# Zero stores from a buffer of their own at steps 24 to 43, all C products of the first chunk on VectorE, and side work at other steps

## What was changed

The zero rows get a buffer of their own (`zeros`), and their twenty stores go out after the row loads of steps 24 to 43. `on_pool` is false in the first chunk, so its sixteen C products are all on VectorE. `stay` loses a wait. The entries of `AT` change for many stages; the cut below shows those ahead of and in the first chunk and a sample of the later ones. The two entries ahead of step 1 of `DELTA_P` and `DU_P` name stages that return at once for chunk 0.

```diff
@@
 MOD_ORDER = (1, 0, 2, 3, 4)
+ZERO_AT = 24
...
 AT = {
-    "LNA_V": (-77.02, -33.07, 5.16, 8.24, 31.62),
-    "DELTA_P": (-56.61, 11.49, 29.327, 45.327, 60.49),
-    "DU_P": (7.653, 13.49, 29.653, 45.653, 61.49),
-    "Y_V": (15.74, 31.86, 47.82, 65.74, 79.521),
-    "LG_V": (31.74, 54.24, 76.24, 79.583, 79.813),
-    "R_CHOOSE2_V": (79.897,),
-    "SQ_A": (-85.81, -6.69, 6.817, 17.49, 34.49),
-    "RMSA_A": (-79.22, 0.49, 15.49, 29.245, 47.653),
-    "HT_A": (-66.03, 1.49, 16.49, 31.653, 48.327),
-    "SILU0_A": (-59.44, 6.163, 20.245, 36.327, 52.245),
-    "SZ0_A": (-46.25, 6.49, 22.327, 38.327, 54.327),
-    "SZ1_A": (-39.66, 8.653, 22.653, 38.653, 54.653),
-    "DBC_A": (-33.07, 8.327, 23.49, 40.653, 56.327),
-    "DP0_A": (-26.47, 10.327, 26.49, 46.327, 61.49),
-    "SOFT_A": (-13.29, 11.49, 30.327, 47.327, 62.653),
-    "GELU3_A": (25.817, 44.735, 57.784, 76.784, 79.612),
-    "XP_T": (-36.06, 4.49, 20.327, 36.327, 52.49),
-    "TR3_T": (28.49, 48.49, 70.327, 79.118, 79.588),
-    "BC_S": (-39.66, 14.49, 27.245, 46.49, 62.49),
-    "MOD_A": (-72.63,),
-    "NEGA_A": (-92.41,),
-    "LNS_A": (6.653, 7.245, 7.49, 7.735, 31.327),
-    "MODB_S": (-59.44, 27.49, 4.49, 6.49, 30.49),
-    "XLD_S": (-79.22, -19.88, 9.653),
-    "WM_S": (9.327,),
+    "LNA_V": (-77.02, -33.07, 4.66, 9.74, 31.66),
+    "DELTA_P": (-86.64, 12.49, 29.327, 45.327, 60.49),
+    "DU_P": (-74.28, 13.49, 29.653, 45.653, 61.49),
+    "Y_V": (15.74, 31.82, 47.82, 65.74, 79.521),
+    "LG_V": (32.74, 53.24, 76.24, 79.583, 79.792),
+    "R_CHOOSE2_V": (79.834,),
+    "SQ_A": (-92.82, -6.28, 6.653, 17.327, 32.653),
+    "RMSA_A": (-86.64, 0.653, 14.49, 29.653, 47.49),
+    "HT_A": (-74.28, 1.49, 15.49, 32.327, 48.49),
+    "SILU0_A": (-68.09, 6.163, 20.327, 36.327, 52.196),
+    "SZ0_A": (-55.73, 6.817, 22.327, 38.327, 52.588),
+    "SZ1_A": (-49.55, 9.49, 22.653, 38.653, 52.784),
+    "DBC_A": (-43.37, 8.49, 24.653, 41.49, 56.49),
+    "DP0_A": (-31.01, 11.327, 28.245, 46.245, 61.245),
+    "SOFT_A": (-18.64, 12.49, 28.735, 46.735, 61.735),
+    "GELU3_A": (25.784, 44.735, 59.49, 76.784, 79.612),
+    "XP_T": (-36.06, 4.49, 20.327, 38.327, 50.653),
+    "TR3_T": (27.49, 48.245, 67.49, 79.118, 79.666),
+    "BC_S": (-39.66, 11.49, 29.653, 46.49, 62.49),
+    "MOD_A": (-80.46,),
+    "NEGA_A": (-37.19,),
+    "LNS_A": (-12.46, 0.327, 6.49, 7.49, 27.327),
+    "MODB_S": (-59.44, 26.49, 3.49, 6.49, 10.49),
+    "XLD_S": (-79.22, -19.88, 15.49),
+    "WM_S": (8.49,),
...
 }
@@ -146,7 +147,7 @@
 
 
 def on_pool(k):
-    return k % STEPS in ON_POOL
+    return k >= STEPS and k % STEPS in ON_POOL
 
 
 def pool_before(k):
@@ -181,6 +182,7 @@
             return ctx.enter_context(nc.semaphore(name))
 
 
+        zeros = sb("zeros", [P, W_PAY])
         x = sb("x", [P, NT, D])
         w_in = sb("w_in", [D, 2 * DI])
         w_conv = sb("w_conv", [D, TAPS, DI])
@@ -288,7 +290,6 @@
         counted = sb("counted", [P, EARLY])
         ones_e = sb("ones_e", [NE, NT])
         slot = sb("slot", [P, NT], U32)
-        zeros = base[:].rearrange("p t d -> p (t d)")[:, 0:W_PAY]
 
         def token_ids(rows):
 
@@ -426,14 +427,14 @@
             xe_flat = xe_dram.rearrange("(p s) w -> p s w", p=P)
 
             def zero_rows(s):
-                sp.dma_start(xe_flat[:, s, :], zeros).then_inc(S["dram_zeroed"], 16)
+                sp.dma_start(xe_flat[:, s, :], zeros[:]).then_inc(S["dram_zeroed"], 16)
 
             beside(-99, 0)
             sp.wait_ge(S["zero_ok"], 1)
             for k in range(NSTEP):
                 row_step(k)
-                if ROWS <= k < ROWS + ST:
-                    zero_rows(k - ROWS)
+                if ZERO_AT <= k < ZERO_AT + ST:
+                    zero_rows(k - ZERO_AT)
                 beside(k, k + 1)
             beside(NSTEP, 999)
 
@@ -472,9 +473,9 @@
             def settle():
                 gp.wait_ge(S["pool_step"], n_step[0])
 
-            step(nc.gpsimd.memset(zeros, 0.0))
+            step(nc.gpsimd.memset(zeros[:], 0.0))
             settle()
-            nc.gpsimd.memset(token_ids(zeros), TOK).then_inc(S["zero_ok"], 1)
+            nc.gpsimd.memset(token_ids(zeros[:]), TOK).then_inc(S["zero_ok"], 1)
             nc.gpsimd.memset(ones[:], 1.0).then_inc(S["ones_ok"], 1)
             step(nc.gpsimd.memset(half[:], -0.5))
 
@@ -545,8 +546,6 @@
 
                 gp.wait_ge(S["hm_ok"], k + 1)
                 gp.wait_ge(S["gate_rows"][k], 16 * (TILES[k] // TB))
-                if k == 0:
-                    gp.wait_ge(S["dram_zeroed"], 16 * ST)
                 if k:
                     gp.wait_ge(S["base_out"], 16 * k)
                 t, kept = pay[:, chunk(k), :], base[:, 0:TILES[k], :]
```

More of the change, by code:

```diff
@@ L53 @@
 AT = {
-    "LN_V": (-88.01, -44.06, -11.09, 5.32, 15.24),
-    "LNA_V": (-77.02, -33.07, 5.16, 8.24, 31.62),
-    "DELTA_P": (-56.61, 11.49, 29.327, 45.327, 60.49),
-    "DU_P": (7.653, 13.49, 29.653, 45.653, 61.49),
-    "Y_V": (15.74, 31.86, 47.82, 65.74, 79.521),
-    "RES_V": (16.24, 32.74, 48.66, 68.66, 79.563),
+    "LN_V": (-88.01, -44.06, -11.09, 4.82, 21.74),
+    "LNA_V": (-77.02, -33.07, 4.66, 9.74, 31.66),
+    "DELTA_P": (-86.64, 12.49, 29.327, 45.327, 60.49),
+    "DU_P": (-74.28, 13.49, 29.653, 45.653, 61.49),
+    "Y_V": (15.74, 31.82, 47.82, 65.74, 79.521),
+    "RES_V": (16.74, 32.24, 48.66, 68.82, 79.563),
     "STREAM_V": (25.74, 47.66, 60.74, 79.24, 79.646),
-    "LN2A_V": (29.24, 48.82, 68.82, 79.542, 79.709),
-    "LG_V": (31.74, 54.24, 76.24, 79.583, 79.813),
+    "LN2A_V": (27.74, 48.82, 68.66, 79.542, 79.709),
+    "LG_V": (32.74, 53.24, 76.24, 79.583, 79.792),
     "R_CHOOSE_V": (79.604,),
@@ L65 @@
     "R_VALUES_V": (79.667,),
-    "R_CMP_V": (79.688, 79.73, 79.75, 79.792, 79.855, 79.876),
-    "R_CHOOSE2_V": (79.897,),
-    "R_RANK_V": (79.771, 79.834, 79.938),
+    "R_CMP_V": (79.688, 79.73, 79.75, 79.813, 79.876, 79.897),
+    "R_CHOOSE2_V": (79.834,),
+    "R_RANK_V": (79.771, 79.855, 79.938),
     "R_SPLIT2_V": (79.917,),
     "R_VALUES2_V": (79.959,),
-    "SQ_A": (-85.81, -6.69, 6.817, 17.49, 34.49),
-    "RMSA_A": (-79.22, 0.49, 15.49, 29.245, 47.653),
-    "HT_A": (-66.03, 1.49, 16.49, 31.653, 48.327),
@@ L74 @@
-    "SILU0_A": (-59.44, 6.163, 20.245, 36.327, 52.245),
-    "SILU1_A": (-52.85, 6.327, 20.735, 36.653, 52.735),
-    "SZ0_A": (-46.25, 6.49, 22.327, 38.327, 54.327),
-    "SZ1_A": (-39.66, 8.653, 22.653, 38.653, 54.653),
-    "DBC_A": (-33.07, 8.327, 23.49, 40.653, 56.327),
-    "DP0_A": (-26.47, 10.327, 26.49, 46.327, 61.49),
-    "DP1_A": (-19.88, 10.653, 29.49, 46.653, 62.327),
-    "SOFT_A": (-13.29, 11.49, 30.327, 47.327, 62.653),
-    "SQ2_A": (20.49, 35.49, 49.49, 69.49, 79.123),
-    "RMS2A_A": (21.49, 40.327, 52.49, 71.49, 79.245),
@@ L84 @@
[L84 to L87, removed]
-    "GELU3_A": (25.817, 44.735, 57.784, 76.784, 79.612),
-    "HMT_A": (30.653, 51.49, 72.49, 79.184, 79.796),
+    "SQ_A": (-92.82, -6.28, 6.653, 17.327, 32.653),
+    "RMSA_A": (-86.64, 0.653, 14.49, 29.653, 47.49),
+    "HT_A": (-74.28, 1.49, 15.49, 32.327, 48.49),
+    "SILU0_A": (-68.09, 6.163, 20.327, 36.327, 52.196),
@@ new lines @@
+    "SILU1_A": (-61.91, 6.327, 20.653, 36.653, 52.392),
+    "SZ0_A": (-55.73, 6.817, 22.327, 38.327, 52.588),
+    "SZ1_A": (-49.55, 9.49, 22.653, 38.653, 52.784),
+    "DBC_A": (-43.37, 8.49, 24.653, 41.49, 56.49),
+    "DP0_A": (-31.01, 11.327, 28.245, 46.245, 61.245),
+    "DP1_A": (-24.82, 11.653, 28.49, 46.49, 61.49),
+    "SOFT_A": (-18.64, 12.49, 28.735, 46.735, 61.735),
+    "SQ2_A": (17.653, 34.49, 49.653, 70.49, 79.123),
+    "RMS2A_A": (23.49, 40.327, 53.49, 72.653, 79.245),
+    "H2T_A": (24.327, 40.653, 55.49, 73.49, 79.306),
@@ L90 @@
+    "GELU0_A": (25.196, 42.49, 57.245, 76.196, 79.429),
+    "GELU1_A": (25.392, 44.245, 57.49, 76.392, 79.49),
+    "GELU2_A": (25.588, 44.49, 57.735, 76.588, 79.551),
+    "GELU3_A": (25.784, 44.735, 59.49, 76.784, 79.612),
+    "HMT_A": (29.327, 50.49, 72.327, 79.184, 79.796),
     "R_EXP_A": (79.368,),
@@ L93 @@
     "R_ROWS2_A": (79.919,),
[L94 to L98, removed]
-    "XP_T": (-36.06, 4.49, 20.327, 36.327, 52.49),
-    "DT0_T": (-27.07, 6.327, 23.858, 43.327, 58.327),
-    "DT1_T": (-18.08, 6.653, 24.49, 43.653, 58.653),
-    "OP0_T": (15.327, 31.327, 47.49, 66.327, 79.039),
@@ L112 @@
-    "LG_T": (30.49, 52.245, 74.49, 79.157, 79.706),
+    "TR_T": (-81.02, -9.09, 12.49, 28.327, 46.49),
+    "XM0_T": (-72.03, 0.49, 16.327, 32.327, 48.49),
+    "XM1_T": (-63.04, 2.49, 16.653, 32.653, 48.735),
+    "Z0_T": (-54.05, 3.49, 18.327, 35.327, 49.49),
+    "Z1_T": (-45.05, 7.327, 18.653, 35.653, 50.327),
+    "XP_T": (-36.06, 4.49, 20.327, 38.327, 50.653),
+    "DT0_T": (-27.07, 7.653, 23.7, 43.327, 58.392),
+    "DT1_T": (-18.08, 8.49, 23.84, 43.653, 58.784),
+    "OP0_T": (15.327, 31.327, 47.327, 64.49, 79.039),
@@ new lines @@
+    "OP1_T": (15.653, 31.653, 47.653, 66.49, 79.078),
+    "TR2_T": (20.653, 37.49, 52.49, 70.49, 79.196),
+    "UP0_T": (21.49, 38.653, 54.327, 73.196, 79.235),
```

(38 more changed lines are left out.)

## The program it belongs to

```python
h = layernorm(x) * (1 + ca) + sa                 # sa..gb: silu(c) @ wmod
# mamba: xz = rmsnorm(h) @ in_proj; u = silu(conv(xm)); dt, B, C = u @ x_proj
delta = softplus(dt @ dt_proj + b);  A = -exp(A_log)
def step(h, t):                                  # 16 states for each of 256 channels
    h = exp(delta_t * A) * h + delta_t * B_t * u_t
    return h, einsum('bdn,bn->bd', h, C_t)
y = (ys + u * Dp) * silu(z);  h = h + y @ out_proj
x = x + ga * (h + mlp(rmsnorm(h)))
h = layernorm(x) * (1 + cb) + sb
top1 = softmax(h @ Wg); each expert takes its best `cap` tokens
x = x + gb * (h with the expert's output put at the tokens taken)
```

## Baseline

| | |
|---|---|
| median of 3 runs | 413.58 us (412.18 to 415.02) |
| profiled execution, its own time | 414.88 us |
| its span in the trace | 413.1 us |
| mean granted TensorE clock | 0.869 |
| busy: TensorE, VectorE, GpSimd, ScalarE | 310.3, 316.3, 284.1, 231.4 us |
| first scan, and first scan of the second chunk | 31.94 us, 75.98 us |

### Profiler output for the unedited kernel

How to read it: one execution, slowest core, us unless ns; L and a number is a source line. 1 busy time by engine, 2 the same in 40 slices (tenths; PEclk the granted TensorE clock), 3 DMA queues, 4 the chain that set the end, 5 groups by cost and what they waited for, 6 DMA issues and landing times. The chain is left out here.

```text
span 413.1 us, 4177 instructions
## 1 busy us (share of the span) xinstructions
PE 310.3 (75%) x1119; PEld 164.7 (40%) x1119; DVE 316.3 (77%) x482; ACT 231.4 (56%) x502; POOL 284.1 (69%) x231
## 2 busy tenths in 40 slices
PE   2829976699886899789689897776867699606980
PEld 1515322343422443335344353252434447306970
DVE  3338868788999799898999979789577798722760
ACT  3475898379777169878189766257815310101430
POOL 1319588999689879988989985877930326540675
PEclk9977988899998899899989996989998955555995
DMA  6257988878855225443335653255500076239311
GB/s 176 98 112 216 287 189 186 274 179 193 216 155 179 92 102 201 141 149 105 123 92 176 156 107 98 72 133 92 124 25 2 26 274 242 96 115 292 123 36 36
DMA packets 39785, 58.78 MB, mean 142 GB/s; under 512 B 3692, under 2 KB 24377, under 8 KB 39506
## 3 DMA queue, kind: packets, MB, share of 16 engines
q1 hardware_dynamic: 38098, 54.31, 46.7%
q0 software_dynamic: 1664, 4.20, 2.9%
HBM read 49.03 MB, written 9.74 MB: 142 GB/s over the span
## 5 line engine op out<-in xcount | busy, mean ns | idle before, releaser
L566 POOL TENSOR_TENSOR arena<-arena 128x1024 f32<-128x1024 f32 (+1 forms) x80 | 153.9, 1939 | 15.2 <-DMA arena<-bc_rows 11.2
L1358 PE MATMUL ps<-arena,consts 128*128 128x512 f32 x256 | 132.5, 655 | 20.5 <-DVE arena L1002 20.5
L991 DVE TENSOR_TENSOR_SCAN ps<-ps,arena 128x1024 f32<-128x1024 f32 (+1 forms) x60 | 111.7, 1862 | 15.9 <-POOL arena L566 9.4
L800 ACT ACTIVATE ps<-arena,neg_a 128x510 f32<-128x510 f32 (+1 forms) x160 | 89.0, 587 | 6.1 <-DVE arena L991 6.1
L1358 PEld LDWEIGHTS ps<-arena,consts 128*128 128x128 f32 x256 | 50.2, 208 | 87.9 <-issue 52.4
L1002 DVE TENSOR_TENSOR arena<-ps,arena 128x1024 f32<-128x1024 f32 (+1 forms) x60 | 60.6, 1010 | 8.3 <-PE ps L1358 3.7
L577 POOL TENSOR_TENSOR arena<-arena 128x1024 f32<-128x1024 f32 (+1 forms) x20 | 38.6, 1929 | 11.1 <-PE ps L1358 6.8
L636 ACT ACT_TABLE_LOAD x33 | 42.3, 1283 | 1.3 <-PEq L1570 0.7
L797 ACT ACTIVATE ps<-consts 128x4 f32<-128x4 f32 (+1 forms) x58 | 10.0, 172 | 54.4 <-DVE arena L1002 51.3
L991 DVE TENSOR_TENSOR_SCAN arena<-ps,arena 128x1024 f32<-128x1024 f32 (+1 forms) x20 | 37.0, 1852 | 4.4 <-ACT ps L800 4.4
L625 POOL DMA_INDIRECT out<-arena x20 | 19.7, 983 | 20.8 <-DVE arena L1198 15.9
(11 more groups left out here) (163 smaller groups left out, 463.9 us busy)
## 6 DMA issues: line engine op xcount, KB each, us to landing
arena<-bc_rows SPq DMA_DIRECT2D x48, 512.0 KB, 4.9
arena<-bc_rows SPq DMA_DIRECT2D x32, 256.0 KB, 5.7
arena<-in_w_e SPq DMA_DIRECT2D x2, 2048.0 KB, 10.8
xe_rows<-base SPq DMA_DIRECT2D x20, 192.5 KB, 6.3
arena<-xe_rows SPq DMA_DIRECT2D x5, 514.0 KB, 8.7
mod_b<-mod_rows SPq DMA_DIRECT2D x3, 768.0 KB, 8.4
arena<-xe_rows SPq DMA_DIRECT2D x5, 256.0 KB, 5.7
pay<-mod_rows SPq DMA_DIRECT2D x8, 128.0 KB, 6.2
```

The costliest lines, as they stand in the source:

```text
L566: nc.gpsimd.tensor_tensor(drive[:, k % DRIVES, 0:NH * w].rearrange("p (h t) -> p h t", h=NH), du[:, c % 2, :, 0:w], rows[:, k % ROWS, 0:1, ...
L800: nc.scalar.activation(to[:, :, 1:T], delta[:, c % 2, j, 0:w].rearrange("p (b t) -> p b t", t=T)[:, :, 1:T], ACT.Exp, scale=neg_a[:, j, n_ ...
L991: v.tensor_tensor_scan(to[:, 0:n], decay[k % 2][:, 0:n], drive[:, k % DRIVES, 0:n], 0.0, ALU.mult, ALU.add).then_inc(S["scanned"], 1)
L1358: ins = mm(ysum[:, a:a + CH], ident, src[:, a:a + CH], start=False, stop=(k % STEPS == STEPS - 1), skip_group_check=True)
```

## Timing with the edit

Change in run time: -1.0%.

| | before | after |
|---|---|---|
| median | 413.74 us, 6 runs (412.18 to 415.02) | 409.34 us, 6 runs (404.86 to 412.91) |
| ratio, 95% interval | | 0.9895 (0.9856 to 0.9935) |
| profiled execution, its own time | 414.88 us | 409.22 us |
| its span | 413.1 us | 407.4 us |

The kernel became about 1% faster, 4.4 us by the medians; the two profiled executions lie 5.7 us apart.

The account below looks back on a forecast made before the run. The prediction held the first chunk's steps bound by turns between engines: 2.5 us from the chunk's end, 3.5 from its steps, less 2.8 of added work, plus 0.3 from the head, about 3.5 us, giving 410.0 us (406.5 to 414.0).

Parts of the forecast that it names:

- The first chunk is bound by turns, not by one engine's work: First chunk's sixteen scan steps, 31.94 to 75.98 us: no engine full, each waits for another or a row load.
- The waits of GpSimd for row loads should mostly go, as the zero stores leave: First chunk's steps: GpSimd's five row-load waits, 6.7 us, mostly go without twenty zero stores; only part reaches VectorE.
- 2.5 us back at the end of the chunk: First chunk's end: about 2.5 of 3.7 us VectorE idling for TensorE's last sum and the second chunk's first drive return.
- 3.5 us from the steps, less 2.8 us of added products: First chunk's steps: 3.5 us gained, less four products of 0.69 us added on VectorE, partly in idle time.
- The moved side work is neutral: Side work moved by the table: no net effect, with an uncertainty of 2 us either way.
- 0.3 us, 0.4 at most, ahead of the first scan: Head: A's exponential leaves ScalarE's way, but transposes had only 0.50 us of room; 0.3 us counted, 0.4 at most.
- The later chunks keep their work and time: Chunks after the first: they keep their work, so no gain or loss was counted there.
- Zero stores late could delay the second chunk's rows: Second chunk's first half: row loads 0.3 us later over twenty steps, side work costing 2 us: about 418 us; slower 0.12.

## Looking back

### Why the prediction was right, and why not for its reasons

It said 410.0 us for the changed kernel, with a range of 406.5 to 414.0, and 409.34 us was measured, from 413.74. The number is in part luck: most terms of the sum missed, on both sides, and the part that it took for neutral matters most. In what follows the first chunk's steps run from its first scan to its last (the sixteenth), and its turn from there to the second chunk's first scan; stretches are read from one profile of each kernel.

**The main cause.** By the profiles 2.8 us of the gain stand in the first chunk (41.20 us instead of 44.04), and they come from two parts of the change that shorten the chunk only together: all of the first chunk's C products on VectorE, and the table's entries in and ahead of the first chunk. In the three profiles with both (the change, the change with early zero stores, the change with old entries after step 16) the first chunk took 41.20, 41.44 and 41.52 us; in the six that lacked one of them, and before, 43.12 to 44.92. By the clock of whole runs: with the old entries before step 16 put back the kernel took 412.71 us, with only those entries new 408.74 us; with the products put back on GpSimd 410.75 us; with the products alone moved 412.95 us, which is not told from before. Whole runs do not prove the pair by themselves: the new table alone, with the products on GpSimd and early zero stores, had a ratio to the kernel before of 0.9891 (0.9832 to 0.9950), as low as the whole change's 0.9895, though its first chunk took 43.55 us. Over the four pairs of kernels that differ in the products alone, moving them lowered the ratio by 0.0022 to 0.0047, and over the four that differ in the zero stores alone, the late ones moved it by -0.0024 to +0.0051, all within the intervals. The rest of the 4.4 us is a balance of gains and losses ahead of the first scan, in the later chunks and at the end, which the runs assign to no part for certain.

**"The first chunk is bound by turns, not by one engine's work": held.** VectorE's idle time in the first chunk fell from 10.0 us to 4.8 while its work grew by 2.4.

**"The waits of GpSimd for row loads should mostly go, as the zero stores leave": the step that failed.** In the first chunk they were 6.3 us before and 5.2 us after (the other 0.4 of the 6.7 us counted on is a wait of 0.46 us at 125.7 us, in the second chunk). With the zero stores put back at steps 5 to 24 they were 6.8 us, and the first chunk still took 41.44 us, the whole kernel 407.82 us. An engine's wait was read as time on the path: GpSimd waited for rows, but the chunk did not grow with that wait.

**"2.5 us back at the end of the chunk": held.** The turn took 3.83 us instead of 6.82. Three us went: the sum no longer ends with the matmuls of a GpSimd product (its wait is 1.22 us instead of 2.13), and the second chunk's drive is ready (1.55 us before). In the kernels that keep the four products on GpSimd the turn was 5.96 to 6.82 us. The new table took the statistics of the last chunk's tokens (0.71 us) out of this place too; with the products moved and the old entries it was 4.27 to 5.44 us.

**"3.5 us from the steps, less 2.8 us of added products": failed, as a sum and in its sign.** The steps took 37.37 us, not less than the 37.22 before. VectorE's idle time in them fell by 2.80 us, not 3.5, and its work rose by 2.95. With the old table the four products cost what they weigh: 39.52 and 39.91 us with them, 37.22 and 36.79 without. With the new one they cost 0.0 and 0.7 us (37.61 against 37.59, 37.37 against 36.65).

**"The moved side work is neutral": failed.** With the products on VectorE the steps took 37.4 to 37.7 us with the new entries and 39.5 to 39.9 with the old ones. In all four pairs of kernels that differ in the table alone, the new one had the lower ratio to the kernel before, by 0.0055 to 0.0134, which is 2.3 to 5.5 us; two of these four pairs have intervals that overlap.

How the table does it is shown only in part. With the products on VectorE and the late zero stores, old entries before step 16 left five side operations of VectorE 2.6 us longer (6.79 against 4.19 us) and the last wait for the sum 1.17 us longer than the new entries did. The operations with `mod_b` grow longer when they begin while a GpSimd product runs: 1.63 us instead of 0.69. The scans, at 1.2 and 2.3 us, do not. The Trainium skill, page "SBUF — State Buffer", section "SBUF: two separate sides", states that a VectorE operation with two SBUF inputs and a GpSimd operation that reads SBUF lock each other out for a whole instruction. By that rule the operations with `mod_b`, with two inputs in SBUF, wait, and the scans, with one of theirs in PSUM, do not; the traces agree, with 0.43 us beside an idle GpSimd and 2.47 us beside a busy one for one and the same instruction. But longer side operations are not what tells the kernels apart: with the products alone moved, under the old table, the five took 4.78 us, less than the 5.23 of the changed kernel, and the steps still took 39.52 us. There the time went into waits: VectorE idled 6.11 us in the steps, 3.44 of them for TensorE to take up earlier products, against 3.50 and 1.15 in the changed kernel. Why these waits are longer with the old table is not shown, and which single entry does it was not tried.

**"0.3 us, 0.4 at most, ahead of the first scan": of the right size, but not confirmed.** The profile has 1.34 us, and most of that is not the change's. Here is the changed kernel's timeline, the first square sums of the first chunk and the first transposes:

```profile
8.12 0.31 ACT L681 ACTIVATE hn<-h 128x128 f32<-128x128 f32 x1 [4.04 <-DVE h L923]
...
11.75 0.69 PE L1233 MATMUL ps<-consts,hn 128*128 128x128 f32 x2
```

The transposes came at 11.75 us instead of 12.75. In all ten profiles they follow the start of TensorE's first matmul with the late-arriving modulation weights (9.54 us before, 9.10 after) by a fixed time: 2.64 to 2.65 us in the five with the new entries, 3.19 to 3.23 us in the five with the old. So the table gives 0.56 us here, not far from the 0.50 that the prediction took as the room; the other 0.44 us is that matmul's start, which waits for a transfer and lay between 8.60 and 9.64 us. That the 0.56 us reach the first scan in full is not shown. From that matmul to the first scan it took 19.82 us with the new entries against 20.29 and 20.37 with the old where the first convolution's sixteen matmuls took 3.67 us, and 21.50 to 22.24 against 21.74 to 22.40 where they took 5.4 to 6.0. Both tables have profiles of either kind, and this moves the first scan by more than the table does: it came at 28.73 to 30.84 us in all nine later profiles, with the old entries as with the new.

**"The later chunks keep their work and time": failed in its terms.** They came to -3.75, +1.32, -1.54, +0.32 and +2.13 us at the end, -1.5 us together. The second chunk took 66.00 us before and 67.35 with the products moved alone, and 62.1 to 63.8 us in all eight others; the two long ones are the two that have both the early zero stores and the old table. The profile before lost 2.0 us there in one VectorE operation that met a GpSimd product, and 1.4 us in a sum that TensorE worked at half its clock. That this goes with the zero stores as such is not shown: late zero stores alone, and the new table alone, each had the short second chunk, and the first of them was 0.2% faster, within its interval. The third chunk's 1.3 us go with the table's later entries (63.8 us in all five profiles with them, 61.8 to 62.5 in all five without), and the fourth chunk's 1.5 us with the whole new table (59.4 to 59.7 us in the four profiles with it, 60.2 to 62.1 in the six others).

The last 2.1 us go with TensorE's clock. Windows view of the stretch in which the last chunk's MLP runs, before and then after, and the wait that ended it:

```profile
314.00:318.00 4.00, 2.97 (x7) 1.88 (x8) 3.69 (x15) 3.11 (x6) 0.00 (x0) 0.66 0.02 4
318.00:322.00 4.00, 3.93 (x25) 2.89 (x24) 2.59 (x10) 0.95 (x2) 0.00 (x0) 0.92 0.00 0
```

```profile
306.30:310.30 4.00, 2.97 (x7) 1.88 (x8) 3.69 (x15) 3.08 (x6) 0.00 (x0) 0.57 0.02 6
310.30:316.85 6.55, 6.55 (x24) 4.79 (x24) 2.60 (x10) 0.98 (x3) 0.00 (x0) 0.50 0.00 0
```

```profile
316.85 0.42 DVE L955 TENSOR_TENSOR h<-ps,h 128x256 f32<-128x256 f32 x1 [3.70 <-PE ps L1326]
```

The same matmuls had a granted clock of 0.92 before from 318 us on, and 0.50 after, to their end; VectorE waited 3.70 us for them, 1.18 before, and this operation came 24.28 us after the scan of step 79 instead of 21.62. Whether the table causes it is open. From step 79 to the end it took 114.1 to 114.8 us in the four profiles with the whole new table and 112.7 to 113.0 us in four of the five with the old later entries; but the fifth, with late zero stores alone, took 116.53 us, and the later entries alone 112.09 us. In the five long ones TensorE was busy 76.1 to 77.3 us in the stretch, in the five short ones 71.6 to 73.3.

**"Zero stores late could delay the second chunk's rows": did not happen.** The second chunk was 62.25 us with them and 62.23 without. Nor did the moved side work cost 2 us on the whole, though its later entries go with the third chunk's 1.3.

### What to carry to other kernels

A wait of an engine is worth its length only if the engine that ends the stretch waits for it in turn; put the suspected cause back by itself before crediting it. Work moved onto an engine can be paid for out of its idle time and shorten a place where others waited, here the turn from one chunk to the next; but the same four products cost 2.3 to 3.1 us of the steps under one schedule of the side work and 0.0 to 0.7 under another. So change the work and its schedule together, and time each without the other. A VectorE operation whose duration differs from its twins' hides a wait for GpSimd inside its busy time, so compare durations, not idle time alone.

### What the runs showed of the hardware

- One VectorE multiplication of 128x256 elements, both inputs in SBUF, took 0.43 us beside an idle GpSimd and 2.47 us when it began 0.34 us into a GpSimd product of 2.52 us. The busy row counts all of it: VectorE was busy 59.21 us in that chunk, and 57.26 us in the one where the operation was short.
- In the changed kernel TensorE was busy for all 6.55 us from 310.3 to 316.85 us, and its granted clock stayed at 0.50 (1.2 GHz) throughout. In the kernel before, the same work had 0.92 after a stretch at 0.66.
- In the changed kernel four scalings of 128x128 elements with one input in SBUF took 2.15 us as a group, and 1.09 us in the kernel before: such an operation can grow too.
- The stretch ahead of the first scan took 28.73 to 31.94 us in ten profiles, and the two tables' ranges overlap: 28.73 to 30.84 us with the new entries there, 29.28 to 31.94 with the old.
